# Order of VectorE's work in the tile loop of a mixture-of-experts layer: token copy, building of the places, reading of the owner

**Trace summary.** The page is one execution under the profiler, slowest core; times in us unless marked ns, Lnnn a source line. Parts: engine busy times, 40 slices in busy tenths (PEclk is TensorE's granted clock), DMA queues, the critical chain, the costliest instruction groups (busy, mean ns, idle before and its releaser), DMA issues.

```text
span 566.8 us, 20156 instructions
## 1 busy us (share of the span) xinstructions
PE 494.3 (87%) x7476; PEld 436.2 (77%) x7476; DVE 345.2 (61%) x881; ACT 345.1 (61%) x773; POOL 193.4 (34%) x166
## 2 busy tenths in 40 slices
PE   3889999779986245999999999999999999989987
PEld 2677477368865234998989988898998989989877
DVE  2538246565686886566666666666656666656657
ACT  1232232344463330888787878888887888878880
POOL 1000200000134202355544454554554555545540
PEclk9999999855799555999999999999999999999999
DMA  9920002810001031376443344734525789899263
GB/s 168 205 60 1 1 2 61 227 49 3 16 18 30 16 93 29 86 216 176 124 104 107 94 132 132 212 87 129 155 68 148 196 227 255 221 262 261 74 152 93
DMA packets 60202, 66.42 MB, mean 117 GB/s; under 512 B 7541, under 2 KB 55960, under 8 KB 60168
## 3 DMA queue, kind: packets, MB, share of 16 engines
q1 hardware_dynamic: 51854, 48.88, 34.0%
q0 software_dynamic: 6656, 15.87, 10.1%
q10 hardware_dynamic: 1658, 1.21, 1.1%
HBM read 58.05 MB, written 7.89 MB: 116 GB/s over the span
## 4 chain that ended last, share of the span: by engine, by line
PE 38%; DVE 25%; issue 11%; ACT 10%; DMA 8%; DVEq 4%; ACTq 3%; SPq 1%; POOL 0%; POOLq 0%
PE ps L472 34%; DVE place L1621 5%; DMA picks_dram<-o_sb,store 4%; ACT ht L1089 4%; DVE xt L1580 3%; ACT ew_use L1069 2%; DVEq L1614 2%; DVE list_col L1618 2%; DMA ew_sb<-in_L_ffn_W_dram 2%; PE ps L712 2%; DMA pixels<-in_x_dram 2%; DVE slot_rel L1616 2%; ACT o_sb L1131 2%; ACTq L1104 1%; DVE store L1558 1%
## 5 line engine op out<-in xcount | busy, mean ns | idle before, releaser
L472 PE MATMUL ps<-xt,ew_use 64*128 64x128 f32 x2412 | 173.1, 286 | 15.2 <-DVE xt L1580 14.2
L472 PEld LDWEIGHTS ps<-xt,ew_use 64*128 64x128 f32 x2412 | 149.0, 192 | 32.5 <-DVE xt L1580 31.2
L1089 ACT ACTIVATE ht<-ps,b_t 128x128 f32<-128x128 f32 x402 | 111.2, 376 | 73.2 <-PE ps L472 72.8
L472 PE MATMUL ps<-ew_use,ht 64*128 64x192 f32 x1584 | 144.0, 328 | 0.0
L472 PEld LDWEIGHTS ps<-ew_use,ht 64*128 64x128 f32 x1584 | 128.3, 188 | 0.2
L1182 POOL DMA_INDIRECT xg<-xn_dram,fetch x70 | 103.2, 1474 | 44.2 <-DVE fetch L1554 24.4
L1216 POOL DMA_INDIRECT picks_dram<-o_sb,store x66 | 65.8, 998 | 143.5 <-DVE fetch L1554 118.0
L1621 DVE TENSOR_TENSOR place<-slot_rel,cst 98x1024 bf16<-98x1024 f32 x70 | 85.8, 1226 | 2.4
L1069 ACT COPY ew_use<-ew_sb 128x1152 f32 (+1 forms) x69 | 81.6, 1182 | 8.0 <-issue 8.0
L1073 ACT COPY ew_use<-ew_sb 128x1152 f32 (+1 forms) x68 | 80.8, 1188 | 0.0
L1656 DVE SCALAR_TENSOR_TENSOR o_sb<-ps,list_sb,o_sb 128x192 f32<-128x192 f32 x66 | 27.6, 418 | 62.5 <-ACT o_sb L1131 62.5
(11 more groups left out here) (228 smaller groups left out, 560.4 us busy)
## 6 DMA issues: line engine op xcount, KB each, us to landing
ew_sb<-in_L_ffn_W_dram SPq DMA_DIRECT2D x64, 288.0 KB
ew_sb<-in_L_ffn_W_dram SPq DMA_DIRECT2D x32, 576.0 KB
picks<-picks_dram SPq DMA_DIRECT2D x7, 588.0 KB
pixels<-in_x_dram SPq DMA_DIRECT2D x21, 112.0 KB, 10.1
xg<-xn_dram,fetch POOLq DMA_INDIRECT x70
picks_dram<-o_sb,store POOLq DMA_INDIRECT x66
w_sb<-in_L_tok_w_dram SPq DMA_DIRECT2D x2, 384.0 KB, 10.2
xn_dram<-hn SPq DMA_DIRECT2D x8, 73.5 KB
```

The costliest lines, as they stand in the source:

```text
L472: return pe.matmul(o, lhs, rhs, start=start, stop=stop)
L1089: act.activation(ht[:, u, m], ps[:, 2 * u + half, r * SLOTS:(r + 1) * SLOTS], ACT.Gelu, bias=b1_cols[:, bass.ds(e * MC + m, 1)]).then_inc( ...
```

**Old kernel.**

| what | value |
|---|---|
| time, median of 3 runs | 563.56 us (562.53 to 565.52) |
| profiled execution, its own time | 568.61 us |
| its span in the profile | 566.8 us |
| PE busy | 494.3 us (87%) |
| DVE busy | 345.2 us (61%) |
| ACT busy | 345.1 us (61%) |
| GpSimd busy | 193.4 us (34%) |
| chain that ended last, by engine | PE 38%, DVE 25%, issue 11%, ACT 10%, DMA 8% |

**Computes.**

```
for g in range(G):
    h = gelu(einsum('nd,edm->enm', xf, W1[g]) + b1[g][:, None, :])
    o = einsum('enm,emd->end', h, W2[g]) + b2[g][:, None, :]
    y = y + einsum('end,ne->nd', o, combine[:, g, :])
```

**Patch.** The function that made the places is split in three: `owner_at` reads the owner into a register, `aim_list` makes `slot_rel` and `list_col`, `build_place` makes `place`. In the loop the copy of the tokens now stands between `aim_list` and `build_place`, and the owner that the next step needs is read behind `build_place` (for the first step of every eight, at the head of the eight). The steps ahead of the loop read the next owner behind `build_place` too.

```diff
-            def make_place(tile_no, u, done):
-                e = dve.value_load(table[0:1, bass.ds(tile_no, 1)], min_val=0, max_val=ALL_E - 1)
+            def owner_at(tile_no):
+
+                return dve.value_load(table[0:1, bass.ds(tile_no, 1)], min_val=0, max_val=ALL_E - 1)
+
+            def aim_list(tile_no, e, u, done):
...
+            def build_place(u):
                 shape = [TC, NC, SLOTS]
...
-            make_place(1, 1, 0)
+            aim_list(1, owner_at(1), 1, 0)
+            build_place(1)
+            owner_next = owner_at(2)
             for tile in range(AHEAD):
...
                 if tile + 2 <= AHEAD:
-                    make_place(tile + 2, tile % 2, SMALL * tile + 3)
+                    aim_list(tile + 2, owner_next, tile % 2, SMALL * tile + 3)
+                    build_place(tile % 2)
+                    if tile + 3 <= AHEAD:
+                        owner_next = owner_at(tile + 3)
...
                         reached.enter_context(dve.If(q * STEP + 2 * pair < n))
+                        if pair == 0:
+                            owner_next = owner_at(q * STEP + (AHEAD + 1))
...
-                            make_place(t + AHEAD + 1, ring_pos(j, AHEAD + 1, 2), done + 1)
+                            aim_list(t + AHEAD + 1, owner_next, ring_pos(j, AHEAD + 1, 2), done + 1)
                             dve.wait_ge(xt_done, t + 3)
                             copy_tokens(ring_pos(j, 2, 2))
+                            build_place(ring_pos(j, AHEAD + 1, 2))
+                            if j + 1 < STEP:
+                                owner_next = owner_at(t + (AHEAD + 2))
                             dve.wait_ge(half_ready, t + 1)
```

**Effect.** The edit saved 3.3% of the run time.

The changed kernel takes 548.23 us, the median of 5 runs (544.92 to 557.63), against 563.02 us before (562.53 to 565.52, 5 runs), so 14.8 us less. Two of the five runs (554.0 and 557.63 us) were slow ones at a lower mean granted clock than the other three (0.917 and 0.904 against 0.926 to 0.940), and the ratio is taken without them. It is 0.9665, with a 95% interval of 0.9614 to 0.9717, which of 563.02 us is 18.9 us less; the three runs in it took 544.92, 545.09 and 548.23 us. The profiled execution took 554.0 us (span 552.2 us, clock 0.917; before 566.8 us and 0.931), so stretches of its trace are compared and not its whole span.

The account below looks back on a forecast made before the run. TensorE was nearly the limit in the tile loop, stopped by one wait for VectorE's token copy. Savings of 18 + 3 + 1.5, about 22 us, less some 4 us for other waits, gave 545.5 us, range 540 to 553 us.

Parts of the forecast that it names:

- The steps ahead of the loop: Before the tile loop, three owner reads were to be saved, some 1.5 us.
- 1.23 us of places and most of 0.61 us of reading: VectorE work taken from ahead of the token copy, which would then begin about 1.7 us earlier, near 404.0 us.
- Where it did not wait, 4.60 us: In the tile loop, a tile without TensorE's wait for the copy took 4.60 us; with it, 5.24 us.
- The gap of 0.15 us: Part of each of the 50 copy waits, some 0.15 us, said to stand there without a wait too.
- Nothing is added but one owner read at the head of every eight steps: The loop's only added work was to be this read; the sum has no term for it.
- The 4 us taken off for other waits: Some 4 us deducted for waits passing to another releaser and an end waiting for the last scatter and read.
- ScalarE's output half and the transfers near the end: Other releasers to which some waits would only pass; part of the some 4 us taken off.
- 18 + 3 - 4 = 17 us: Copy waits: about 18 us between 255 and 545 us, some 3 more over the whole loop, some 4 taken off.
- The way to the slower side: Owner reading holds VectorE's sequencer, late places delay TensorE's list in up: 0.2 us a tile, 577 us; slower chance 0.03.

**Why the prediction was right, and where its steps missed.**

**The main cause, shown.** The gain comes from TensorE no longer waiting for VectorE's copy of the tokens in the tile loop. Before, it waited 26.1 us in 50 times between 222 and 520 us; after, once, for the first tile. Tiles went from 4.96 us on average (327.41 over 66) to 4.48 us for plain ones, and 66 tiles from 327.41 to 310.33 us, 17.1 us less. Either of the two ways of getting the copy done earlier, taken alone, brought the same tiles down to about 4.5 us. The forecast of 545.5 us (540 to 553) named this mechanism, and the time was 548.23 us, or 0.9665 of before. It also said that the copy would be done about a microsecond before TensorE needs it; that was 0.97 us.

**The two parts are not two shares.** The forecast took both 1.23 us of places and most of 0.61 us of reading from ahead of the copy and priced them, rightly, by the wait and not by their sum; that either would do it did not say. TensorE lacked 0.48 us a tile on average (4.96 less 4.48), which is less than either. With the copy moved alone plain tiles mostly took 4.48 to 4.73 us, with the reading moved alone 4.48 us, and the ratios were 0.9659 and 0.9656. Once the copy is moved the early reading gives the loop little: 66 tiles took 306.07 us with the copy moved alone and 305.63 us with both, in the variant that reads the owner at the head of an eight where it was. It widens the margin of the copy, from 0.31 us (or 0.11 us with the reading alone) to 0.97 us.

**"Where it did not wait, 4.60 us": missed.** The forecast took the shorter of two alternating tiles as the pace of TensorE by itself. It was a tile that waited too, too briefly for the profile to name a wait. The gap of 0.15 us that the forecast took off each wait, as standing there without a wait too, was part of that same wait. In the trace of before, VectorE and TensorE around that tile:

```profile
410.31 0.55 DVE L1580 COPY xt<-ps 128x384 f32<-128x384 f32 x1
410.55 1.19 ACT L1069 COPY ew_use<-ew_sb 128x1152 f32 x1
410.91 0.41 PEld L472 LDWEIGHTS ps<-xt,ew_use 64*128 64x128 f32 x6
```

(The last row is cut by the end of its view, at 411.2 us.) The copy ended at 410.86 us and the load began at 410.91 us. In the kernel before, every `up` of the loop but the first starts 0.05 us behind the copy's end like this; in the changed kernel it starts about 1 us behind it, and 0.04 to 0.08 us before the last load of `down` has ended, so no gap is left. The true pace is 4.48 us, so 0.12 us a tile, 8 us over 66 tiles, were missing from the expected gain.

**"Nothing is added but one owner read at the head of every eight steps": right in words, put at nothing in the sum.** That reading stands in front of the sum of the list, whose row offsets TensorE waits for before its transposes. It cost 0.66 us in each eight, 5.3 us in all: with this one reading put back behind the offsets, the tile there fell from 5.50 to 4.84 us and the kernel took 0.9566 of before (542.7 us, in a series where before was 570.27 us). Altogether a head of an eight, with the tile behind it (4.58 us), costs about 1.1 us more than plain tiles, near 9 us for eight of them; what is not the reading stands at the loop's jump, where VectorE is still idle for 0.35 us with the reading put back; this rest was not taken apart.

**The 4 us taken off for other waits: too small, and mostly under another name.** The forecast named ScalarE's output half and the transfers near the end. After the change the 66 tiles take 14.6 us more than 66 times 4.48 us (before, 31.7 us more): the heads of the eights 9 us, two tiles near the end 3.5 us, the first two tiles, at mean granted clocks of 0.50 and 0.79, 2.3 us. Of the two near the end, the one of 6.36 us is what the forecast named: ScalarE's half of the output waited 1.9 us for a scatter to land. Before the transposes of the other, of 6.11 us, TensorE stood idle for 1.5 us, and what released it is not shown. The forecast's net for the loop, 18 + 3 - 4 = 17 us, is the measured 17.1 us by luck: the pace was set too slow by 8 us, and the 4 us for other waits stood against some 12.5 us at the heads and near the end.

**The steps ahead of the loop: nearly right.** Given 1.5 us, measured 2.0 us (20.23 to 18.23 us); with the early reading alone they took 18.25 us too, with the copy alone 20.15 us, so it is the reading.

**The way to the slower side did not come.** It held that the reading keeps VectorE's sequencer until the places are done and that the list comes late. The reading did vanish behind the places: `slot_rel` follows the store offsets with no idle time where there were 0.61 us, so VectorE's sequencer read the owner while the engine still made the places of 1.22 us, and TensorE names no wait for the places in the tile loop. The Trainium skill, "Advanced Engine Details and Errata", section Engine Queue Depths, gives VectorE a queue of depth 8 on this chip; the trace agrees in so far as the reading disappears behind the places, and no run shows the depth. Where the reading was left in front of `slot_rel`, with the copy moved alone, TensorE did wait for late places, seven times and 1.6 us in all.

**What to carry to other kernels.**

Read the pace of the limiting engine from a tile where its input was ready with time to spare, and not from the shortest tile without a named wait: compare the end of the producer with the start of the consumer. When two things are taken from in front of the same wait, the wait is worth only its own length, so ask whether one of them is enough: here either was, and the second brought a cost of its own. And when a reading is moved early, look at what it now stands in front of: here seven of eight readings became free and the eighth moved from a place with slack to one without.

**What the runs showed of the hardware.**

**A VectorE copy that ends with GpSimd's scatter.** `list_col` (98 x 72, bf16, memory to memory) takes 0.18 us or up to 0.44 us. In the kernel before, 28 of 57 between 240 and 520 us were longer than 0.22 us, and each of the 28 ended within 0.03 us of the end of one of GpSimd's scatters (L1216); with the copy moved alone it was 36 of 61, all of them likewise. GpSimd with the copy moved alone:

```profile
400.25 0.99 POOL L1216 DMA_INDIRECT picks_dram<-o_sb,store  x1 [2.22 <-DVE fetch L1554]
```

and the list's copy in it:

```profile
400.93 0.31 DVE L1621 COPY list_col<-list_src 98x72 bf16 x1
```

Both end at 401.24 us. In the whole change the list's copy starts at 403.17 us, before the scatter at 403.33 us, and with the early reading, alone or in the whole change, none of 60 is longer than 0.22 us. With the head's reading put back seven of 61 are, at most 0.26 us long; these start just before a scatter does and end long before it.

When the copy starts decides it. In the kernel before, the 28 long copies started 0.54 to 0.75 us into a scatter of 1.0 us. Of the 29 short ones 12 also started inside a scatter, eight of them 0.17 to 0.54 us and four 0.80 to 0.86 us into it, and one inside a gather. A copy of 0.18 us that ends with the scatter began its real work some 0.81 us into it, so an estimate from these starts and ends is that the copy is held up between 0.54 and 0.81 us of the scatter, and hardly elsewhere in it. The Trainium skill, "SBUF — State Buffer", section Who interferes with whom, says that VectorE's copies in a two-port mode and GpSimd take one shared port pair in turns, the later one blocked until the other's instruction ends. That the copies are held up only beside GpSimd agrees with a shared port. That they are held until the scatter's end does not: they would then end 0.18 us behind it, and those that start earlier in it would be long too. No run here took the port itself apart.

**The clock behind the loop.** TensorE's granted clock was 1.00 in the stretch from its first load behind the loop to the end for the kernel before and for the copy alone (14.08 and 13.97 us), and 0.89, 0.85 and 0.84 for the three kernels with the early reading (15.63, 15.62 and 15.72 us), in which some 3 us near the start ran at the lower of the two levels, 1.2 and not 2.4 GHz (pairs of loads 0.64 us apart instead of 0.33). In all five the engine had stood idle for 2.7 to 2.8 us just before. So some 1.6 us of the gain were given back behind the loop in these executions. Why three fell and two did not is open: each is one execution, and no run took it apart.

**The clock ahead of the loop.** The stretch up to the owner's weight load, the same code in all kernels, took 195.4, 196.3, 198.0, 200.2 and 203.1 us in the five traces, at mean granted clocks of 0.89, 0.89, 0.87, 0.86 and 0.84 in this order (the last two are the kernel before and the whole change). The spread of 7.7 us is more than the difference between any two of the changed kernels in the loop (5.6 us), so their medians need not rank them as the traces do: the copy alone and the early reading alone have medians of 549.07 and 549.44 us, and loops of 306.07 and 311.21 us.
